# Moving loads between queues, an earlier signal for the first keys, and value tiles behind their attend, in a fused attention and expert kernel

## The diff under test

The rope table and the two broadcast bias rows are issued by SP among the weight loads instead of by ACT, which loses its wait for the second half of x. POOL signals the first half (the keys) of the first key/value residual by itself, and the first key projection waits for that signal. POOL does the second query's sine product before it splits the weights of Q3. DVE takes the statistics of the second half of x in two portions. In window -1 the query projection comes ahead of the second turning of rows. In windows 30 to 40 and 61 to 63 (those at or past `HALF - 2` without pairs) a value tile is run in its own window, behind attend, and not in the next one. The router's rank product moves from slot 2 to slot 4 of window 38, and the scaling of the routing weights to window 39.

```diff
-        if n == RANKS and slot == 2:
+        if n == RANKS and slot == 4:
             found.append(("R",))
...
+    def stays(n):
+        return HALF - 2 <= n < UNITS and not pairs_of(n)
+
+    def third_of(n):
+        return chunks_of(n)[2:] if stays(n) else []
...
-        return g[1] + over_from(n) + g[2] + out + g[3] + g[4] + own + [("Z", n)] + (
-            [("O", n + 1)] if n == UNITS - 2 else []) + g[5] + g[6]
+        over = over_from(n) if not stays(n - 1) else []
+        return g[1] + over + g[2] + out + g[3] + g[4] + own + [("Z", n)] + (
+            [("O", n + 1)] if n == UNITS - 2 else []) + third_of(n) + g[5] + g[6]
...
             load("KV", 0, 0)
             sp.dma_start(accB[:, TB:2 * TB, :], xv[:, TB:2 * TB, :]).then_inc(x_in[1], 16)
-            for which in kinds[1:]:
+            load("Q0", 0, 0)
+            sp.dma_start(rope_t[:, :], rope_table).then_inc(rope_in, 16)
+            for which in kinds[2:5]:
+                load(which, 0, 0)
+            sp.dma_start(bO_t[:, :], b_O...broadcast_to([P, D])).then_inc(bc_in, 16)
+            sp.dma_start(be_t[:, :], bias_e...broadcast_to([P, E])).then_inc(bc_in, 16)
+            for which in kinds[5:]:
                 load(which, 0, 0)
...
-                for hi, lo, raw in parts:
+                for i, (hi, lo, raw) in enumerate(parts):
                     last = pool.tensor_tensor(lo, raw, hi.bitcast(f32), ALU.subtract)
+                    if job == ("KV", 0) and i == 0:
+                        last.then_inc(wk_done, 1)
                 last.then_inc(w_done, 1)
...
                     if n == -2 and job[0] == "Q3":
                         q_sin(n, it)
                         first_powers(1)
+                        q_sin(n + 1, it)
                     weights(job, it)
                 name_choice(n)
                 if n == -1:
-                    q_sin(n, it)
                     normalise(n, it)
...
-                    until(pe, w_done, JOB[("KV", a)] + 1, it, JOBS_W)
+                    if ch == ("Krope", 0):
+                        pe.wait_ge(wk_done, 1)
+                    else:
+                        until(pe, w_done, JOB[("KV", a)] + 1, it, JOBS_W)
...
                         pe.wait_ge(cx_ev, 1)
+                        project(("Qrope", 2), it)
                         turn_xr(1)
-                        project(("Qrope", 2), it)
...
                     guests(n, 1)
-                    for ch in over_from(n):
+                    for ch in over_from(n) if not stays(n - 1) else []:
                         project(ch, it)
...
+                    for ch in third_of(n):
+                        project(ch, it)
                     guests(n, 5)
                     if nxt:
                         turn_probs(n + 1, 0, it)
...
-            act.wait_ge(x_in[1], 16)
-            act.dma_start(rope_t[:, :], rope_table).then_inc(rope_in, 16)
-            act.dma_start(bO_t[:, :], ...).then_inc(bc_in, 16)
-            act.dma_start(be_t[:, :], ...).then_inc(bc_in, 16)
...
-            row_stats(1)
+            row_stats(1, range(TB, TB + 2))
             ve.wait_ge(cx_ev, 1)
             turned(xrT, 0, 0, bS, L1)
+            row_stats(1, range(TB + 2, NT))
             variances(1)
...
                     then(ve.tensor_reduce(rsm[:, 3], weights, AX.X, ALU.add))
+                if n == RANKS + 1:
+                    weights = x2r[:, :, D + 1 + TOPK:ROW]
                     then(ve.tensor_scalar(rsm[:, 0], rsm[:, 3], 1e-12, None, ALU.max))
```

More of the change, by code:

```diff
@@ L395, in attention_pair_moe_kernel @@
             for stage in ("swapped", "sin_done", "sum_done", "hi", "lo"))
-        w_hi, w_done = sem("weights_hi"), sem("weights_split")
+        w_hi, w_done, wk_done = sem("weights_hi"), sem("weights_split"), sem("first_key_split")
         merged, rows_scaled = sem("residual_merged"), sem("rows_scaled")
@@ L494, in _ @@
             sp.dma_start(accB[:, TB:2 * TB, :], xv[:, TB:2 * TB, :]).then_inc(x_in[1], 16)
-            for which in kinds[1:]:
+            load("Q0", 0, 0)
+            sp.dma_start(rope_t[:, :], rope_table).then_inc(rope_in, 16)
+            for which in kinds[2:5]:
+                load(which, 0, 0)
+            sp.dma_start(bO_t[:, :], b_O.rearrange("(a d) -> a d", a=1).broadcast_to([P, D])).then_inc(bc_in, 16)
+            sp.dma_start(be_t[:, :], bias_e.rearrange("(a d) -> a d", a=1).broadcast_to([P, E])).then_inc(bc_in, 16)
+            for which in kinds[5:]:
                 load(which, 0, 0)
@@ L1168, in _ @@
             act.activation(nmax_t[:, 0:1], mhalf_t[:, 0:1], ACT.Exp).then_inc(table_in, 1)
-            act.wait_ge(x_in[1], 16)
-            act.dma_start(rope_t[:, :], rope_table).then_inc(rope_in, 16)
-            act.dma_start(bO_t[:, :], b_O.rearrange("(a d) -> a d", a=1).broadcast_to([P, D])).then_inc(bc_in, 16)
-            act.dma_start(be_t[:, :], bias_e.rearrange("(a d) -> a d", a=1).broadcast_to([P, E])).then_inc(bc_in, 16)
             def squares(tiles):
@@ L1417, in tiles_of, with row_stats @@
                 return range(b * TB, (b + 1) * TB)
-            def row_stats(b):
+            def row_stats(b, tiles):
                 ve.wait_ge(x_in[b], 16)
-                for t in tiles_of(b):
+                for t in tiles:
                     did(ve.bn_stats(stats[:, t, :], accB[:, t, :]), "stats", t)
@@ L1448, in normal_row @@
                                          ALU.subtract, ALU.mult), "xn", t)
-            row_stats(0)
+            row_stats(0, tiles_of(0))
             variances(0)
```

## The program it belongs to

```python
x = L0_attn_x                       # (2, 512, 256)
xn = _layernorm(x)
x = x + _L0_attn_ref(xn, ...) + _L0_ffn_ref(xn, ...)

# _L0_attn_ref: 16 heads of 128, causal softmax, biases on Q, K, V, O
q = einsum('bpd,hde->bphe', x, W_Q) + b_Q      # k, v alike
out = einsum('bqhe,hed->bqd', softmax(masked q k^T) v, W_O) + b_O

# _L0_ffn_ref: a whole layer of its own
x = rmsnorm(hidden_states, ln1_w)
q = x @ wq; k = x @ wk; v = x @ wv             # 16 query heads, 4 key/value heads
q = q * cos + rotate_half(q) * sin             # rotary; k alike
x = resid + softmax(masked q k^T) v @ wo
xn = rmsnorm(x, ln2_w)
probs = softmax(xn @ gate_w.T)                 # 32 experts
sel = top_k(probs + bias_e, 4); rw = probs[sel] / sum(probs[sel])
return x + sum over sel of rw * (silu(xn @ weg) * (xn @ weu)) @ wed
         + (silu(xn @ wsg) * (xn @ wsu)) @ wsd
```

## Where the time went without the edit

| what | value |
|---|---|
| median of 3 runs | 765.23 us (764.35 to 765.55) |
| the profiled execution | 767.44 us, its span 765.6 us |
| granted TensorE clock | 0.998 |
| PE busy | 741.5 us, 97% of the span |
| DVE, ACT, POOL busy | 543.1, 488.9, 476.4 us |
| PE, the first transposes of turned rows (L863) | start 8.99 us, 1.17 us for 8 |
| first splitting of Q weights on POOL (L687) | start 13.26 us, 0.54 us idle before, ended by the rope table's landing |
| transfer of the rope table, 512 KB | issued on ACTq at 9.01 us, 4.2 us to landing |
| transfers of wk and wv, 128 KB each | issued on SPq at 1.24 and 1.79 us, median 3.1 us to landing |

### One profiled run, no edit

One profiled execution on the slowest core, in us unless ns is written; L12 is line 12 of the kernel. 1 busy time (PEld: TensorE's weight loads), 2 busy tenths in 40 slices (PEclk: granted clock), 3 DMA queues, 4 the chain that ended last, 5 costly groups with the idle time before them and its releaser, 6 DMA issues. The chain is left out here.

```text
span 765.6 us, 14411 instructions
## 1 busy us (share of the span) xinstructions
PE 741.5 (97%) x4647; PEld 661.1 (86%) x4647; DVE 543.1 (71%) x1688; ACT 488.9 (64%) x1220; POOL 476.4 (62%) x550
## 2 busy tenths in 40 slices
PE   6799999999999999999989999999999999999997
PEld 3679898888889898989878989999989999999986
DVE  5888978797978887766698667555556565555574
ACT  3777777687777775677436665555656555666552
POOL 4757678686967685336355774466565856655553
PEclk9999999999999999999999999999999999999999
DMA  6001000000110099601002453476967876677634
GB/s 196 9 15 36 8 29 15 21 16 21 42 29 29 15 282 266 149 15 35 23 29 49 118 187 99 101 171 144 223 164 169 196 167 160 146 162 167 127 59 138
DMA packets 102691, 76.99 MB, mean 101 GB/s; under 512 B 6918, under 2 KB 101466, under 8 KB 102618
## 3 DMA queue, kind: packets, MB, share of 16 engines
q1 hardware_dynamic: 91426, 62.74, 29.4%
q0 software_dynamic: 10608, 12.61, 10.4%
q10 hardware_dynamic: 584, 0.73, 0.3%
HBM read 51.36 MB, written 24.69 MB: 99 GB/s over the span
## 5 line engine op out<-in xcount | busy, mean ns | idle before, releaser
L701 POOL TENSOR_SCALAR probs<-probs,inv_sum 128x128 f32<-128x128 f32 x240 | 141.2, 603 | 151.0 <-DVE inv_sum L1488 145.9
L1204 ACT ACTIVATE probs<-probs,neg_max 128x128 f32<-128x128 f32 (+3 forms) x256 | 143.0, 559 | 119.8 <-DVE neg_max L1482 118.6
L873 PE MATMUL s<-k_heads,q_heads 128*128 128x256 f32 (+2 forms) x576 | 137.9, 360 | 1.6 <-DVE neg_max L1482 1.2
L1482 DVE CUSTOM_DVE_ANT_0 probs<-s,mask 128x128 f32<-128x128 f32 (+3 forms) x256 | 120.0, 485 | 14.8 <-PE s L873 10.1
L763 POOL DMA_INDIRECT moe_sum_dram<-late,slot_tokens x63 | 99.2, 1574 | 40.9 <-ACT late L1292 27.8
L1497 DVE TENSOR_TENSOR probsT<-t,probsT 128x384 fp32r<-128x384 f32 (+2 forms) x192 | 101.2, 548 | 10.9 <-ACT probsT L1219 10.6
L1219 ACT ACTIVATE probsT<-t 128x384 fp32r<-128x384 f32 (+2 forms) x192 | 90.1, 487 | 17.9 <-PE t L1021 17.6
L873 PEld LDWEIGHTS s<-k_heads,q_heads 128*128 128x128 f32 x576 | 90.8, 190 | 7.8 <-DVE neg_max L1482 4.1
L1021 PE MATMUL t<-ident,probs 128*128 128x128 f32 x640 | 94.6, 274 | 2.8 <-POOL probs L701 2.1
L1021 PEld LDWEIGHTS t<-ident,probs 128*128 128x128 f32 x640 | 74.7, 140 | 12.4 <-POOL probs L701 4.1
L873 PE MATMUL zb<-probsT,v_heads 128*128 128x512 f32 (+2 forms) x351 | 69.3, 342 | 2.1 <-DVE probsT L1497 1.7
(11 more groups left out here) (262 smaller groups left out, 1582.0 us busy)
## 6 DMA issues: line engine op xcount, KB each, us to landing
x_slots_dram<-mask SPq DMA_DIRECT2D x1, 8480.0 KB, 41.4
late<-x_slots_dram SPq DMA_DIRECT2D x32, 265.0 KB, 4.7
late<-in_L_ffn_weg_dram SPq DMA_DIRECT2D x63, 128.0 KB, 3.1
late<-in_L_ffn_weu_dram SPq DMA_DIRECT2D x63, 128.0 KB, 3.1
late<-in_L_ffn_wed_dram SPq DMA_DIRECT2D x63, 128.0 KB, 3.5
moe_sum_dram<-mask SPq DMA_DIRECT2D x2, 1152.0 KB, 7.2
raw_qk<-in_L_ffn_wq_dram SPq DMA_DIRECT2D x16, 128.0 KB, 2.2
raw_o<-in_L_ffn_wo_dram SPq DMA_DIRECT2D x8, 256.0 KB, 2.7
```

The costliest lines, as they stand in the source:

```text
L701: pool.tensor_scalar(piece, piece, rinv[:, u % 2, i:i + 1], 1.0, ALU.mult, ALU.mult).then_inc(p_norm, 1)
L873: m = pe.matmul(dst, lhs(a), rhs(b), start=first and i == 0, stop=last_ and i == 2, skip_group_check=skip)
L1204: act.activation(piece, piece, ACT.Exp, bias=nmax[:, u % 2, i:i + 1], scale=-1.0, accum_out=rsum[:, u % 2, i:i + 1]).then_inc(e_done, 1)
L1482: ve.tensor_tensor_reduce(pr[:, u % 2, P_OFF[i]:P_OFF[i] + width], bS[i % 2][:, 0:width], mask_t[:, S - width:S], INV_SCALE, BIG, ALU.add, ...
```

## On the chip

About level: a run takes 0.28% less time than it did.

The kernel after takes 763.85 us (median of 22 runs, 762.22 to 765.68) against 765.71 us before (22 runs, 764.35 to 768.41). The ratio is 0.9972, with a 95% interval of 0.9963 to 0.9981: faster by about 2.1 us. The profiled execution took 765.54 us, its span 763.7 us, at a mean granted clock of 0.995 (before: 0.998).

What follows compares the result with a forecast made beforehand. TensorE was taken as busy nearly everywhere, so only its waits at the start and around the middle counted: 2.3 + 0.2 + 2.0 = 4.5 us, giving 760.7 us; predicted 760.8 us, range 758.6 to 763.6.

Steps and rivals of the forecast that it cites:

- The start: Up to the first key projection: with ScalarE's wait and issues gone, it ends near 12.1 us, some 2.3 us earlier.
- the query projection ahead of the second turning: At the start: it fills a wait of TensorE, but VectorE and GpSimd end last there; counted at 0.2 us.
- One reason given: At the start: ScalarE, idle 5.54 us for x's second half and then issuing three transfers, holds up the first key projection.
- The middle: 330 to 490 us: value tile between attend and turning covers waits for VectorE and GpSimd, winning 2.0 of 3.9 us.
- The way to the other side: Later routing, earlier TensorE: the 0.8 us wait for gathered rows grows by 4.5 and about 2 more, 767 us; slower: 0.04.

## Afterwards

### Why the prediction was right in its direction and wrong in its size

Forecast were 4.5 us less; measured were 2.1 us (ratio 0.9972, 0.9963 to 0.9981). **The main cause of the measured gain is the load order at the start**: with nothing changed but the rope table and bias rows issued by SyncE behind the first query weights, and ScalarE's wait for the second half of x gone, the kernel took 2.0 us less by the ratio of 0.9974 (medians 763.56 and 765.88 us). With the whole start changed, and the middle as before, it took 2.4 us less (ratio 0.9968).

*The start, forecast 2.3 us plus 0.2 us for the query projection ahead of the second turning.* The mechanism was right: ScalarE's wait held up the first key projection. The trace of after has its split of the weights at 5.82 us instead of 10.39, the end of the first key projection at 12.56 us instead of 14.44 (1.9 us, forecast 2.3), and the attend of unit 0 2.62 us earlier; TensorE, full behind it, carries that to unit 33 (2.69 us). The rope table, early in its queue, held nothing up: GpSimd went on to the query weights at 10.95 us, right behind the key/value weights, where before it waited 0.54 us for the table. The size was about right too. With the start alone changed the kernel took 2.4 us less by the ratio, and over the runs at a mean granted clock of 0.999 or more 2.1 us (762.98 against 765.10 us). One trace can't say it more closely: three executions with the start of before have the attend of unit 0 at 35.27, 35.79 and 34.18 us; in the first two ScalarE's wait for the second half of x ended at 9.01 and 8.87 us, in the third at 7.87 us.

One reason given was incomplete. Taking only the wait away, with the rope table left on ScalarE's queue, changed nothing that can be measured (765.20 against 765.44 us, ratio 0.9998, 0.9984 to 1.0013), although ScalarE was just as early. The table, issued at 3.42 us beside the second half of x, landed at 10.0 us, and that half, issued 1.1 us earlier, at 10.2 us; VectorE waited for it ahead of the residuals. With the table behind it in x's own queue, that half landed at 9.0 us. By these runs the gain needs both, an engine that doesn't wait and a table that stays behind x in x's own queue. The Trainium skill states, on its page "DMA: Bandwidth & Descriptors", section "Queues, rings and completion order", that each DMA engine goes round the queues that have work, packet by packet, and takes the descriptors of one ring in order; the two traces agree (that half of x landed at 10.2 us, behind the table, with the table on the second queue; at 9.0 us, with the table at 10.8 us, when both were on one queue, and VectorE began on it at 9.57 us without waiting).

*The middle, forecast 2.0 us: this is the step that failed.* It was argued that the value tile, put between attend and the turning of probabilities, covers the waits for key residuals (2.9 us) and for GpSimd (1.0 us), and that 2.0 of these 3.9 us are won. The cover was counted where the tile came to and not where it had been. With the value tiles moved alone the key waits fell to 0.4 us and those for GpSimd to nothing, and others made up for it: 1.3 us of the router's rank product for VectorE's choice of the experts, 1.1 us for the probabilities' residuals, 0.5 us more for `neg_max` (the row maxima) and 0.8 us for the value tile's own residual. TensorE's waits were 4.8 us in sum against 4.7 us, and the time from the attend of unit 33 to that of unit 42 was 113.82 us against 113.78 us, at the same loss to the clock; at a clock of 0.999 or more the kernel took 765.25 against 765.10 us. The rank product shows it most plainly: the value tile, 1.55 us long, had stood right ahead of it and covered its wait. In the full change, with the rank product in a later slot, that wait is gone, others are longer, and the sum is 4.4 us. The timeline of TensorE in window 40 has three of the waits that remain:

```profile
408.49 0.46 PE L1026 MATMUL s<-k_first,q_first 128*128 128x128 f32 x2 [0.52 <-DVE k_heads L1555]
...
409.14 1.60 PE L890 MATMUL j<-w_o,zT 128*128 128x256 f32 x12
411.69 0.44 PE L1041 MATMUL t<-ident,probs 128*128 128x128 f32 x2 [0.94 <-DVE probsT L1516]
412.49 1.49 PE L890 MATMUL s<-k_heads,q_heads 128*128 128x384 f32 x6 [0.37 <-DVE neg_max L1501]
```

Between the first scores and the turning of the last probabilities only the output projection is left (L890, 1.60 us); before, the value tile (some 1.5 us) stood there too. That VectorE's routing work is what makes the residuals late in these windows was argued from such lines, not tried. Moving the rank product and the scaling alone gave 0.4 us between units 33 and 42, 1.5 us won in one window and 1.1 us given back in the next. Value tiles and rank product together are worth some 0.4 us in place of 2.0: the full change took 762.62 us and the start alone 762.98 us over the runs at 0.999 or more.

*The clock, not forecast at all.* At a mean granted clock of 0.999 or more the full change is worth 2.5 us (762.62 against 765.10 us); over all runs 2.1 us. TensorE's mean clock was lower in more of its runs: 0.996 or less in 8 of 22, and in 5 of 12 with the value tiles moved alone, against 9 of 106 in kernels with the value tiles at their old place (7 of 71 among those measured beside the value tiles alone). These counts speak for the tiles' place; the bound of 0.996 was not named ahead of the runs. By what way it would act is not shown, and putting back the one tile ahead of the router's logits left 3 of 12.

*The way to the other side*, a longer wait for the gathered rows (767 us), did not come: that wait was 0.3 us after and 0.8 us before. It does not go by how early TensorE is, either: with the loads alone unit 42 was 3.10 us earlier and there was no such wait, with the wait alone taken out 2.87 us earlier and it was 1.1 us.

### What to carry to other kernels

Before crediting moved work with covering a wait, ask what it covered at its old place: in a stretch where two engines are close to each other, reordering the fuller one hands the wait on. An engine that only issues a transfer should not wait for another transfer to do so; put both in one queue in order of use, and check what the transfer will run beside if it goes out earlier on another queue. And read a gain of a few tenths of a per cent at equal clock, unit by unit, before explaining it.

### What the runs showed of the hardware

The mean granted clock differs between executions of one and the same kernel: from 0.993 to 1.000 in 58 of the kernel before. In the traces that have a fall, it stands at or right behind the router's logits (32 products of 32 columns). In the full change's execution the clock stood at 0.55 from 360 to 365 us; in that of the loads moved alone, the same stretch of the windows view reads

```profile
360.00:365.00 5.00, 5.00 (x35) 4.53 (x35) 1.92 (x8) 1.83 (x5) 4.21 (x9) 1.00 0.37 105
```

with a clock of 1.00. The Trainium skill's page "TensorE: Matmul & The Clock Gate", section "Part 1: The HAM clock gate (the 'warmup' mystery)", lists two states of the clock, 1.2 and 2.4 GHz; the record fits that, a mean of 0.55 being a stretch almost wholly at the lower one. The timeline of TensorE has the logits of the full change at

```profile
357.95 4.68 PE L959 MATMUL j<-gate_cols,late 128*128 128x32 f32 x32 [0.16 <-ACT late L1297]
362.45 2.91 PE L890 MATMUL j<-xnT,w_qk 128*128 128x512 f32 x6
```

and the projection behind them took 2.91 us, where the same six products took 1.65 us in window 35. Ahead of the fall, from 355 to 360 us, TensorE was busy for 4.84 of 5 us: some 1.2 us of products of 256 columns, 0.4 us of transposes, 1.5 us of scores of up to 384 columns, and then 2 us of the logits. From unit 33 to unit 42 the loss of 1.7 us by the clock's record went with 1.6 us of time (113.78 us before, 112.22 us with the loads alone, which lost none).

The landing of one and the same load, the second half of x, differed by 1.1 us between executions of the same start (7.87, 8.87 and 9.01 us). With the 512 KB table issued 1.1 us behind it on the other queue it landed at 10.2 us, after the table (10.0 us). The runs before at a mean clock of 0.999 or more spread from 764.02 to 767.27 us; whether this landing is all of that spread is not shown.
